# Chunk-wise inputs for two routers, a scan and node features, earlier one-hots and node weights, and a new order of causal attention tiles

## The edit

- Both routers, the second scan's inputs and the node features wait for one chunk of XF at a time, and the reader of the routers waits by chunk too. The scan's second inputs are scaled on VectorE instead of ScalarE.
- The spread and the one-hots of the first two gather groups are made while the second scan runs. The largest remaining key and the two source and target masks are made after the next layer norm instead of before the scan. GpSimd's residual waits for the edge fields.
- The product that clears bank 7 moves from before the gather to behind it. The flag that tells whether more passes are needed is loaded at the start of the pass on VectorE, and behind the gather on TensorE.
- The nodes' own weights are computed at the end of the pass, their exponential and the parts of the sum that need no edge before the branch on the flag.
- The attention tiles run in the order 1, 4, 7, 8, 6, 5, 3, 2, 0, and the layer norm behind them takes the chunks in the order 2, 1, 0.

```diff
+        ORDER = (1, 4, 7, 8, 6, 5, 3, 2, 0)
+        CHUNK_ORDER = (2, 1, 0)
+        CHUNK_DONE = [max(ORDER.index(i) for i in range(BC * c, BC * c + BC)) for c in range(NCH)]
...
# GpSimd
+            pool.wait_ge(fields_ready, 2)
             residual(6, flat(X), row(w("Dskip")), ALU.mult, also=True)
...
# ScalarE
+            for c in range(NCH):
+                act.wait_ge(bu_ready, NCH + 2 * c + 1)
+                nc.scalar.activation(SA[:, 0, c * CH:(c + 1) * CH], ps[:, 3 + c, 0:CH], ACT.Copy,
+                                     scale=lam[:, 8:9]).then_inc(force_ready, 1)
             for s in range(2):
-                for c in range(NCH):
-                    act.wait_ge(bu_ready, NCH + s * NCH + c + 1)
-                    nc.scalar.activation(SA[:, s, c * CH:(c + 1) * CH], ps[:, (3 + s * NCH + c) % 8, 0:CH], ACT.Copy,
-                                         scale=lam[:, 8:9]).then_inc(force_ready, 1)
+                turned_onehots(0, s, s, first=True)
...
             edge_pass(0)
+            act.wait_ge(node_shift_ready, 1)
+            nc.scalar.activation(node_w[:, 0, :, :, :], node_w[:, 1, :, :, :], ACT.Exp).then_inc(node_exp_ready, 1)
             act.wait_ge(flag_ready, 1)
             more = act.value_load(flag[0:1, 0:1], min_val=0, max_val=1)
...
-            act.wait_ge(node_shift_ready, 1)
-            nc.scalar.activation(node_w[:, 0, :, :, :], node_w[:, 1, :, :, :], ACT.Exp).then_inc(node_exp_ready, 1)
...
# VectorE
-            dve.wait_ge(router_ready, 1)
             for c in range(NCH):
+                dve.wait_ge(router_ready, c + 1)
...
             edge_fields(0)
+            for c in range(NCH):
+                dve.wait_ge(bu_ready, NCH + 2 * c + 2)
+                V.tensor_scalar(SA[:, 1, c * CH:(c + 1) * CH], ps[:, (6 + c) % 8, 0:CH], lam[:, 8:9], None, ALU.mult).then_inc(force_ready, 1)
             dve.wait_ge(force_ready, 4 * NCH)
             scan(1)
...
             layernorm(flat(H), flat(X), 7, arrive=after_scan)
+            edge_rest(0)
...
                 V.tensor_scalar(flag[:, bass.ds(it, 1)], small[0:1, 8:9], 1.0, None, ALU.min).then_inc(flag_ready, 1)
+                first_more = None
+                if not reg:
+                    dve.wait_ge(flag_ready, 1)
+                    first_more = dve.value_load(flag[0:1, 0:1], min_val=0, max_val=1)
...
+                if not reg:
+                    node_weights()
                 hold(dve, scattered, it * GN + GN, reg)
...
-            edge_pass(0)
+            more = edge_pass(0)
             dve.wait_ge(counted, COUNTS)
             V.tensor_copy(pair_counts[:, :], ps[:, 4, 0:2 * NHI]).then_inc(counts_used, 1)
             dve.wait_ge(counts_joined, 1)
             V.tensor_copy(n_last[:, :], ps[:, 4, CH:CH + NT]).then_inc(counts_used, 1)
+            dve.wait_ge(node_exp_ready, 1)
+            link(V.tensor_tensor(four(a0), four(table[:, E2:FEAT, :]), per_head(own), ALU.mult))
             dve.wait_ge(counts_used, 2)
-            more = dve.value_load(flag[0:1, 0:1], min_val=0, max_val=1)
+            link(V.tensor_tensor(far, far, n_last[:, :].unsqueeze(1).broadcast_to([P, E2, NT]), ALU.mult))
+            link(V.tensor_tensor(den, own, far, ALU.add))
+            link(V.tensor_tensor(four(a1), four(bc(last_node[:, E2:FEAT], NT)), per_head(far), ALU.mult))
+            link(V.tensor_tensor(a0, a0, a1, ALU.add))
             with dve.If(more > 0):
...
# TensorE
             def router(t, name):
-                pe.wait_ge(xf_ready, NCH * (t + 1))
                 for c in range(NCH):
+                    pe.wait_ge(xf_ready, NCH * t + c + 1)
                     for j in range(BC):
                         last = MM(ps[:, 3 + c, j * D:(j + 1) * D], XF[:, (BC * c + j) * P:(BC * c + j + 1) * P], w(name), start=True, stop=True)
-                last.then_inc(router_ready, 1)
+                    last.then_inc(router_ready, 1)
...
             for i in range(EARLY):
                 count(i, i)
+            pe.wait_ge(fields_ready, 2)
+            for s in range(2):
+                spread(0, s, s, first=True)
...
+                if fresh:
+                    MM(ps[:, 5, 0:FEAT], ident[:, P - 1:P].broadcast_to([P, P]), table[:, 0:FEAT, NT - 1], start=True, stop=True).then_inc(last_ready, 1)
+                    pe.wait_ge(flag_ready, 1)
+                    first_more = pe.value_load(flag[0:1, 0:1], min_val=0, max_val=1)
+                    MM(ps[:, 7, 0:FEAT * NT], zeros[:, :], table[:, 0:FEAT, :].rearrange("p f t -> p (f t)"), start=True, stop=False,
+                       skip_group_check=True)
...
-            pe.wait_ge(node_shift_ready, 1)
+            pe.wait_ge(counts_used, 2)
             for n in range(AHEAD):
                 hidden(n)
...
-            def scores3(i):
-                c = i // BC
-                pe.wait_ge(q3_used, c + 1)
-                pe.wait_ge(k3_used, NCH if i else 1)
-                if i >= 2:
-                    pe.wait_ge(p3_ready, 2 * (i - 2) + 2 if i < 4 else 2 * (i - 1) + 2)
+            def scores3(n):
+                i = ORDER[n]
+                pe.wait_ge(q3_used, NCH if n else i // BC + 1)
+                pe.wait_ge(k3_used, NCH if n else i // BC + 1)
+                if n and (i >= 4 or ORDER[n - 1] >= 4):
+                    pe.wait_ge(p3_ready, 2 * n)
+                elif n >= 2:
+                    pe.wait_ge(p3_ready, 2 * n - 2)
...
             def turn_attended(i):
                 pe.wait_ge(o3_copied, i + 1)
+                if ORDER[min(i + 1, LAST)] == LAST:
+                    pe.wait_ge(p3_ready, 2 * i + 4)
```

More of the change, by code:

```diff
@@ L291, in scores_rest, with probabilities, turned_probabilities @@
             return ps[:, 4, b * P:(b + 1) * P]
-        def probabilities(i, b):
-            return Gw[:, (2 * (i % 2) + b) * N:(2 * (i % 2) + b) * N + (i + 1) * P]
-        def turned_probabilities(i, b, j, m=1):
+        def probabilities(n, b):
+            return Gw[:, (2 * (n % 2) + b) * N:(2 * (n % 2) + b) * N + (ORDER[n] + 1) * P]
+        def turned_probabilities(n, b, j, m=1):
             at = (b * KB + j) * P
-            return (PTw if i % 2 else PRw)[:, at:at + m * P]
+            return (PTw if n % 2 else PRw)[:, at:at + m * P]
         def out3_channels(i):
@@ L303, in turn_chunks @@
         def turn_chunks(u):
-            i, before = u // 2, sum((v // 2 + 4) // 4 for v in range(u))
+            i, before = ORDER[u // 2], sum((ORDER[v // 2] + 4) // 4 for v in range(u))
             return [(before + n, j, min(4, i + 1 - j)) for n, j in enumerate(range(0, i + 1, 4))]
@@ L471, in _, with squares @@
             norms = [0]
-            def squares(chunks=range(NCH), ahead=True):
+            def squares(chunks=range(NCH), ahead=True, order=tuple(range(NCH))):
                 if chunks[0] == 0 and ahead:
@@ L478, in squares @@
                     act.wait_ge(centred_ready, NCH * norms[0] + c + 1)
-                    nc.scalar.activation(chunk(T1, c), chunk(XC, c), ACT.Square).then_inc(squared, 1)
+                    nc.scalar.activation(chunk(T1, order[c]), chunk(XC, order[c]), ACT.Square).then_inc(squared, 1)
                 if chunks[-1] == NCH - 1:
@@ L527, in mlp4_out, with turned_onehots @@
                 nc.scalar.activation(out_channels(c), ps[:, 7, 0:CH], ACT.Copy).then_inc(out_copied[3], 1)
+            def turned_onehots(it, g, s, first=False):
+                act.wait_ge(spread_ready, it * GN + g + 1)
+                nc.scalar.activation(distance[s], ps[:, 5 + s, :], ACT.Abs, bias=w("iota_p"), scale=-1.0).then_inc(low_read, 1)
+                act.wait_ge(low_read, it * GN + g + 1)
+                if not first:
+                    act.wait_ge(gathered, it * GN + g - 1)
+                nc.scalar.activation(turned_oh[s], distance[s], ACT.Relu, bias=1.0, scale=-1.0).then_inc(oht_ready, 1)
             act.wait_ge(weights_in[0], 16)
@@ L643, in edge_pass @@
             def edge_pass(it):
[L644 to L654, removed]
+                if not isinstance(it, int):
+                    for s in range(2):
+                        turned_onehots(it, s, s)
                 with act.Fori(1, GN // 2) as r:
                     for s in range(2):
-                        turned_onehots(2 * r + s, s)
+                        turned_onehots(it, 2 * r + s, s)
                 act.wait_ge(edge_shift_ready, it + 1)
@@ L717, in _, with expo @@
                 nc.scalar.activation(NF[:, c * CH:(c + 1) * CH], ps[:, 3 + c, 0:CH], ACT.Identity, bias=w("bq3"), scale=1.0).then_inc(q3_used, 1)
-            def expo(i, b):
-                u = 2 * i + b
+            def expo(n, b):
+                u = 2 * n + b
                 act.wait_ge(shift3_ready, u + 1)
-                if i >= 2:
+                if n >= 2:
                     act.wait_ge(pt3_ready, TURN_CHUNKS[u - 3])
                 bias = den3[:, 1, u:u + 1]
-                to, width = probabilities(i, b), min((i + 1) * P, 1024)
```

(128 more changed lines are left out.)

35 lines of the change are left out of this document (12 added, 23 removed).

## What the kernel has to compute

```python
# L1 ffn: one expert of 32 for each token
idx = jnp.argmax(x @ router_w.T + router_b, axis=-1)
out = relu(relu(x @ W1[idx] + b1[idx]) @ W2[idx] + b2[idx])

# L2 attention: a complex diagonal linear recurrence over the tokens
Bu = x @ (B_re + 1j * B_im).T * gamma
states = associative_scan(combine, (Lambda, Bu), axis=1)
y = real(states @ C.T) + x * D

# L2 ffn: a graph attention layer gives the gates of 4 experts (top 2)
h = x @ W_gat
a_src, a_dst = (h * att_src).sum(-1), (h * att_dst).sum(-1)
e = leaky_relu(a_src[src] + a_dst[dst])        # 262144 edges and a loop at each node
ee = exp(e - segment_max(e, dst)[dst])
agg = segment_sum(h[src] * (ee / segment_sum(ee, dst)[dst]), dst) + b_gat
scores = layernorm(agg).mean(over heads); w = softmax(top_2(scores))
out = sum_e gate_e(w) * (gelu(x @ W1[e] + b1[e]) @ W2[e] + b2[e])

# L3 attention: causal, one head of 64 channels
attn = softmax(where(causal, (x @ Wq + bq) @ (x @ Wk + bk).T * 64 ** -0.5, -inf))
y = attn @ (x @ Wv + bv)

# L3 ffn: top 2 of 8 experts for each token, summed without weights
idx = top_k(x @ Wg + bg, 2)
```

## Baseline

| what | us |
|---|---|
| median of 3 runs (lowest, highest) | 624.03 (623.24, 625.5) |
| profiled execution, its own time | 625.97 |
| span of the profile | 624.2 |
| busy: TensorE matmul | 387.9 |
| busy: VectorE | 429.3 |
| busy: ScalarE | 261.9 |
| busy: GpSimd | 79.2 |

### Its profile

The page is one execution under the profiler, slowest core; times in us unless marked ns, Lnnn a source line. Parts: engine busy times, 40 slices in busy tenths (PEclk is TensorE's granted clock), DMA queues, the critical chain, the costliest instruction groups (busy, mean ns, idle before and its releaser), DMA issues.

```text
span 624.2 us, 7209 instructions
## 1 busy us (share of the span) xinstructions
PE 387.9 (62%) x2295; PEld 218.0 (35%) x2296; DVE 429.3 (69%) x1075; ACT 261.9 (42%) x546; POOL 79.2 (13%) x54
## 2 busy tenths in 40 slices
PE   5896625939030216966045883996368678756997
PEld 2223424423020215324044662554132345544332
DVE  0888986988989967979974698995846455542000
ACT  2002223746740042543011885771555356742554
POOL 0000450310010020003000464551000000000000
PEclk9998555858655575987565897799679799975999
DMA  9900000000000000000000000000000000000001
GB/s 338 420 2 0 1 0 0 2 1 0 0 2 0 0 1 0 1 1 2 0 0 0 2 0 0 0 0 2 2 0 2 0 1 1 1 1 2 0 14 25
DMA packets 7343, 12.83 MB, mean 21 GB/s; under 512 B 4112, under 2 KB 4112, under 8 KB 6928
## 3 DMA queue, kind: packets, MB, share of 16 engines
q1 hardware_dynamic: 7312, 12.45, 5.4%
HBM read 11.84 MB, written 0.59 MB: 20 GB/s over the span
## 4 chain that ended last, share of the span: by engine, by line
PE 35%; DVE 21%; issue 9%; ACT 5%; POOL 3%; POOLq 0%; DVEq 0%; ACTq 0%
PE ps L1561 5%; PE ps L1833 4%; PE ps L1579 4%; DVE SA L1177 4%; POOL G L435 3%; DVE SA L1178 3%; PE ps L1539 2%; DVE SA L1180 2%; PE ps L1947 2%; PE ps L1744 2%; PE ps L1987 1%; PE ps L1735 1%; PE ps L1976 1%; DVE st L789 1%; PE ps L1896 1%
## 5 line engine op out<-in xcount | busy, mean ns | idle before, releaser
L511 ACT ACTIVATE G<-ps,weights_sb 128x384 f32<-128x384 f32 x96 | 50.2, 577 | 39.5 <-PE ps L1564 31.0
L1539 PE MATMUL ps<-weights_sb,X 128*128 128x128 f32 x63 | 15.1, 425 | 65.8 <-DVE X L809 65.8
L1561 PE MATMUL ps<-XF,weights_sb 64*128 64x384 f32 x192 | 47.2, 575 | 0.3 <-DVE st L1132 0.3
L479 ACT ACTIVATE T<-XC 128x384 f32<-128x384 f32 x27 | 14.0, 521 | 73.7 <-DVE XC L790 73.5
L1744 PE MATMUL ps<-weights_sb,SA 128*128 128x128 f32 x54 | 11.6, 371 | 53.2 <-DVE SA L1180 53.2
L1579 PE MATMUL ps<-G,weights_sb 128*64 128x384 f32 x192 | 42.3, 519 | 1.7 <-ACT G L511 1.6
L1833 PE MATMUL ps<-G 128*128 128x360 f32 x96 | 35.0, 508 | 10.8 <-POOL G L447 10.7
L1527 DVE TENSOR_TENSOR H<-ps,H 128x384 f32<-128x384 f32 x3 | 1.7, 558 | 50.6 <-PE ps L1586 50.6
L1539 PEld LDWEIGHTS ps<-weights_sb,X 128*128 128x128 f32 x63 | 12.5, 224 | 67.2 <-issue 44.3
L960 DVE TENSOR_TENSOR gam<-gam,digit_values 128x864 bf16<-128x864 bf16 (+1 forms) x30 | 32.8, 1137 | 0.0
L1807 PE MATMUL ps<-parts,ring 128*128 128x72 bf16 (+1 forms) x288 | 28.3, 251 | 4.4 <-ACT ring L651 4.0
(11 more groups left out here) (412 smaller groups left out, 977.3 us busy)
## 6 DMA issues: line engine op xcount, KB each, us to landing
gam<-gammaT SPq DMA_DIRECT2D x2, 2048.0 KB, 13.6
G<-edges SPq DMA_DIRECT2D x2, 1024.0 KB, 12.3
weights_sb<-weights SPq DMA_DIRECT2D x1, 1385.0 KB, 15.8
weights_sb<-weights SPq DMA_DIRECT2D x1, 955.5 KB, 13.2
weights_sb<-weights SPq DMA_DIRECT2D x1, 900.0 KB, 12.0
weights_sb<-weights SPq DMA_DIRECT2D x1, 867.0 KB, 12.2
out<-H SPq DMA_DIRECT2D x6, 96.0 KB, 1.8
XF<-xT SPq DMA_DIRECT2D x1, 512.0 KB, 4.5
```

The costliest lines, as they stand in the source:

```text
L511: nc.scalar.activation(held_hidden(n, b), hidden_bank(n, b), func, bias=bias[:, j:j + 1]).then_inc(g_ready[m], 1)
L1539: last = nc.tensor.transpose(ps[:, c, j * P:(j + 1) * P], blk(src, BC * c + j), ident)
L1561: last = MM(hidden_bank(n, b), w(w1, own[b])[:, j * P:(j + 1) * P], XF[own[b], at], start=True, stop=gate is None)
```

## Measured

Faster: a run takes 2.4% less time than it did.

The changed kernel takes 609.82 us (median of 4 runs, 609.24 to 611.0), the kernel before beside it 624.76 us: ratio 0.9763, 95% interval 0.9732 to 0.9795, faster by 14.9 us. The same kernel in a second comparison came to 611.44 against 624.44 us: ratio 0.9792 (0.9768 to 0.9816), 13.0 us. The forecast was 612.0 us with a range of 607.0 to 617.5.

What follows compares the result with a forecast made beforehand. The prediction saw a chain of handovers with no engine full, each piece worth what it takes out of that chain. Its terms 2.8 + 3.1 + 3.5 + 2.6 = 12.0 us gave 612.0 us, range 607.0 to 617.5.

Steps and rivals of the forecast that it cites:

- Waits by chunk: Routers, scan's inputs and node features: products follow the turn at once and two of three bias additions hide; 2.8 us.
- the scan's inputs: Products for the second scan's inputs, started chunk by chunk behind the turn: 0.6 us saved.
- The node features: Node features started chunk by chunk: 0.4 us saved; the moved masks should fit under the turn and these features.
- The routers: Both routers started chunk by chunk behind the turn: 1.0 us saved at the first, 0.8 at the second.
- Gather: Before the first gather product: clearing bank 7, spread and one-hots leave the path; VectorE's flag load takes little back; 3.1 us.
- the 24 groups behind keep their pace: Gather groups behind the first product: they run no slower when it starts earlier, within the 3.1 us.
- Node weights: End of the pass: about half the small steps and the flag load leave VectorE's end; 3.5 us of a possible 5.
- Attention: Smallest tile last: last tile's 18.0 us about halved, the middle loses overlap, tile 8's copies delay tile 6; 2.6 us net.
- The stall behind tile 8: Attention's middle: copies of tile 8's nine blocks hold tile 6 up, already taken off in the 2.6 us net.
- The other side: Tile 8's stall, flag loads and branches, and moved masks delaying the table eat the savings: 628 us; chance of slower 0.01.

## Looking back

### Why the prediction was right, and where its terms were off

**The main cause.** The kernel is a chain of short steps, and the change takes waits and small steps out of that chain at seven places without taking much work away: 624.76 to 609.82 us, ratio 0.9763 (0.9732 to 0.9795), and 624.44 to 611.44 us in a second measurement, with VectorE's busy time unchanged (429.3 and 429.5 us). No one place explains it. The parts of the change, by the stages that go back to about their old length when a part alone is undone: waits by chunk 4.7 us net (the kernel without this part took 615.04 us), node weights and flag load ahead of the branch 4.0 us (615.39), the gather's head 2.7 to 3.4 us (613.77), the attention order 2.7 us (613.84). That is 14.1 to 14.8 us, where the prediction added up 12.0: the parts were the right ones, and two of the four terms were too small. "Six traces" below are the profiles of the kernels that keep the waits by chunk: the whole change twice, three kernels with another part undone, and one with only bank 7's clearing product back ahead of the gather.

**Waits by chunk: 2.8 us predicted, 4.7 measured.** The prediction set 1.0 and 0.8 us for the two routers, 0.6 for the second scan's inputs and 0.4 for the node features. That a wait for all three copies costs TensorE a gap behind the turn to channels was right. Mis-sized was the scan's inputs: from that turn to the scan it took 9.80 us before and takes 7.82 us. The gap itself was one part; the larger one is the clock. With the 0.58 us gap between turn and products the 12 products took 6.34 us and 6.32 us (in the kernel before, and with all waits by chunk undone), without it 5.18 to 5.35 us in the six traces. The profile's windows from 5 to 7 us behind the start of the turn give busy times and, in the column PEclk, the granted clock. The kernel before, the one with all waits by chunk undone, and the changed one:

```profile
core 0: us, PE busy (x) PEld busy (x) DVE busy (x) ACT busy (x) POOL busy (x), PEclk, DMA share, GB/s
285.36:287.36 2.00, 2.00 (x5) 1.09 (x4) 1.83 (x8) 0.60 (x2) 0.78 (x1) 0.50 0.00 0
```

```profile
284.52:286.52 2.00, 2.00 (x5) 1.08 (x4) 0.62 (x1) 0.02 (x2) 1.92 (x2) 0.50 0.00 0
```

```profile
283.33:285.33 2.00, 2.00 (x7) 0.95 (x5) 0.82 (x2) 1.06 (x2) 1.92 (x2) 1.00 0.00 0
```

The granted clock stood at 0.50 (1.2 GHz) when the turn began, after 4.89 us of idle time in all three. At this distance from the turn it is still 0.50 where the hole was, and 1.00 (2.4 GHz) where the products followed at once; in the other five of the six traces it is 1.00 too. The Trainium skill, "TensorE: Matmul & The Clock Gate", section "Part 1: The HAM clock gate", states that "the default state is throttled, and activity releases the throttle"; these rows agree with it. The output of the scan, which nothing in the change touches, is 0.4 us shorter in the six traces (11.07 to 11.19 us, otherwise 11.54 and 11.55), its 36 products 6.03 to 6.15 us instead of 6.52. Here too the clock rose sooner: from 4 to 5 us behind the first of these products it is 1.00 in the six traces, 0.64 and 0.65 in the other two. Why that goes with the waits stays open. The node features gave 0.9 us.

**The routers: 1.0 and 0.8 us predicted, 1.54 and 1.24 measured at the routers, 0.2 to 0.9 of it given back behind each.** From the turn of the layer norm's output to the turn of the gates it took 12.36 us and takes 10.82, at the second router 11.82 and 10.58: the hole and the hidden additions of the biases, as predicted, but more of it. But the experts behind the first router then took 34.8 to 35.1 us instead of 34.3, and the last MLP 55.2 to 55.5 us instead of 54.6 to 55.0, because the clock stays low longer behind the turn of the gates. At the first router it is at 1.00 from 4 to 6 us behind that turn in the kernel before and with the waits undone, and at 0.60 to 0.78 in the six traces; at the second it is 0.74 and 0.92 against 0.50 to 0.59. Why it rises later there is open. Two of these windows:

```profile
249.30:251.30 2.00, 2.00 (x16) 0.52 (x12) 2.00 (x11) 1.89 (x4) 0.00 (x0) 1.00 0.00 0
```

```profile
248.20:250.20 2.00, 2.00 (x10) 0.61 (x8) 2.00 (x10) 1.28 (x3) 0.00 (x0) 0.60 0.00 0
```

(The first is the kernel with all waits by chunk undone, 4.0 us behind its gate turn; the second the one with only the attention order undone, 4.0 us behind its own.) The prediction priced the routers alone and left this out. From each router's first turn to the end of the stage behind it the change saves 0.8 to 1.1 us at the first (46.68 to 45.6 and up to 45.9) and 0.7 to 1.0 us at the second (66.78 to 65.8 and up to 66.0), so the two errors nearly cancel: that the net comes close to the predicted 1.0 and 0.8 is luck.

**Gather: 3.1 us predicted, 2.6 and 3.3 measured in the two traces of the whole change.** The prediction took clearing, spread and one-hots off the path. The first gather product did come 3.4 us sooner against the table's parts. Its step "the 24 groups behind keep their pace" missed something: the first folds. In the changed kernel GpSimd starts its first fold 8.02 us after it started the all-reduce of the score maximum, though the mask for it was done 3 us earlier, and VectorE waits for it (timeline of the changed kernel):

```profile
333.67 0.39 POOL L435 PARTITION_ALL_REDUCE score_max<-local_max  x1 [47.62 <-DVE local_max L1283]
337.76 0.76 DVE L1314 TENSOR_TENSOR G<-ps,PT 128x576 f32<-128x576 f32 x1 [1.72 <-PE ps L1832]
...
341.69 1.73 POOL L440 TENSOR_TENSOR G<-G 128x360 f32<-128x360 f32 x2 [7.64 <-DVE G L1316]
342.60 0.53 DVE L1326 TENSOR_REDUCE SA<-G 128x40 f32<-128x360 f32 x1 [1.64 <-POOL G L440]
```

The row names VectorE as releaser, but its masks had long been done. That this start sets the end of the gather shows in the five traces with clearing, spread and one-hots all off the path (the whole change twice, and the kernels with waits, node weights or attention order undone): the first fold starts 7.33 to 8.33 us after the start of the all-reduce, and the last fold comes 32.23 to 32.25 us behind the first in each of them; it was 34.26 us in the kernel before. With only the clearing product put back ahead of the gather, the first mask came 1.4 us later, but the last fold 32.74 us behind the first: 0.5 us show, and 0.9 us are hidden behind GpSimd. That kernel took 610.93 us beside 611.44 us for the change in the same comparison. The spread of GpSimd's start, 1.0 us, is also why the stage gave 2.6 us in one trace and 3.3 in the other. That the 8 us belong to the entry into its loop and not to the all-reduce is only argued, from VectorE passing its wait for the maximum within 2 us; it wasn't tried.

**Node weights: 3.5 us predicted, 4.0 to 4.25 measured.** Moving the load and about half of the small steps off the end was right. VectorE's gap ahead of the rest fell from 4.39 to 2.96 us, and the steps behind `n_last`, the last count copied from PSUM, from 6.38 to 3.6 us. One reading was off: the 4.2 us that the prediction gave to VectorE's load and branch are TensorE's idle time (4.18 us). VectorE's own gap ended only with the product that TensorE issued behind it, so in the kernel before the path ran through TensorE's load and branch. In the changed kernel that product stands ahead, and TensorE is idle for 2.98 us at the same place. With load, product and node weights put back it was 3.95 us; the load was not moved by itself. ScalarE, for which the prediction took something off, does not set the end: it was ready for the square root of the layer norm behind 0.77 us before VectorE asked for it. On the branch the Trainium skill, "Runtime: NRT & Kernel Launch", section "Instruction fetch mechanics", states that a taken branch to a far target must first fetch its instructions; the 2.96 us of idle time on VectorE that wait for nothing shown would fit that, but no run here separates the fetch from the rest.

**Attention: 2.6 us predicted, 2.7 measured.** 59.05 to 56.34 us, and 59.06 us with the rising order put back alone. The last tile fell from 18.0 to 6.3 us, 11.6 less, and the rest of the stage grew by 8.9 us. The prediction had put the first at half of 18.0, so 9 us, and with 2.6 us net left 6.4 for the second: both were about 2.5 us too small, and the net came out right because they cancel. The stall behind tile 8 that the prediction took off is there. Timeline of the changed kernel, the third chunk of tile 8's turned probabilities and the scores of tiles 6 and 5:

```profile
510.02 0.14 PEld L2007 LDWEIGHTS ps<-weights_sb,G 128*128 128x128 f32 x1 [1.31 <-ACT PT L743]
...
510.39 1.77 PE L1978 MATMUL ps<-SA,NF 64*128 64x512 f32 x8
...
517.50 1.56 PE L1978 MATMUL ps<-SA,NF 64*128 64x512 f32 x8
```

Tile 6 follows the nine blocks of tile 8 and takes 7.11 us from its scores to the next ones; in rising order it took 6.11.

**The other side**, a slower kernel because flag loads, moved masks and tile 8's stall eat up the gains, did not come. The stall is there, but the stage is 2.7 us shorter. Behind its flag load VectorE still waited 1.72 us for the first gather product, and the moved masks ended at 329.64 us, 0.4 us before the node features were there.

### What to carry to other kernels

In a kernel that is a chain of handovers, look for a wait on all parts where the first part is enough, and for setup that stands between the last input and the first use; price the hole itself, but also what the hole does to TensorE's clock behind it, in both directions. When a stage is moved forward, ask which other engine starts late for reasons of its own: its start is the next floor. Compare stage lengths between fixed instructions and not times of whole executions when parts of 3 us in 610 are to be told apart.

### What the runs showed that I had not expected

- One hole of 0.58 us behind a turn of 2.15 us made the 12 products behind it take 6.3 instead of 5.2 to 5.35 us.
- With the routers' waits by chunk the stage behind each router took 0.2 to 0.9 us more, and the clock rose later behind the turn of the gates.
- GpSimd's first fold started 7.3 to 8.3 us after the start of its all-reduce in all six traces where the mask was ready before it, though the row gives the all-reduce 0.39 us; where nothing else had changed in the gather, the last fold followed the first by 32.23 to 32.25 us.
